# A state-space layer and two dense layers on eight cores: other banks for the exponents, a third buffer for w_out, and transfers in another order

### What is the reference?

```python
def mamba2_mixer(u, ...):
    zxbcdt = einsum('bld,ed->ble', u, in_proj_w)
    z, xBC, dt = split(zxbcdt, ...)
    xBC = silu(causal_conv(xBC) + conv_b)
    x, Bm, Cm = split(xBC, ...)            # 32 heads of 64, state of 128
    dt = softplus(dt + dt_bias)
    dA = exp(dt * -exp(A_log))
    def step(h, (dA, dt, B, x, C)):
        h = h * dA + dt * B (x) x
        return h, h . C
    y = scan(step) + D * x
    y = rmsnorm(y * silu(z), ssm_norm_w)
    return einsum('ble,de->bld', y, out_proj_w)

xn = layernorm(x)
h = xn + mamba2_mixer(rmsnorm(xn, norm_w), ...)
h = h + down(silu(gate(rmsnorm(h))) * up(rmsnorm(h)))      # inner size 2752
x = x + h + ffn(xn)        # silu(gate) * up, then down; int32 weights / 127, inner size 3072
```

### What was edited?

It does six things. The exponent products 3, 5 and 6 of the scan go into banks of `pair`, which are free at that time, and the waits follow. VectorE's sum of the scan's output (`tail`) and its second copy of y^T (`yt_out(1)`) stand between `score(4)` and `score(5)`, no longer behind `score(5)`. The first half of the scores is made a unit earlier and copied ahead of the chain of the decays on VectorE, with ScalarE's logarithm two units earlier. w_out comes through three buffers. The loads of x for the dense layer wait for weight slices. Group 4 of the weights is issued ahead of the down weights.

```diff
-           cv("s_ws1", OFF["R_E"] + 16 * CW * 2, [128, DM], F32)]
+           cv("s_ws1", OFF["R_E"] + 16 * CW * 2, [128, DM], F32),
+           cv("s_ws2", rs + 12288, [128, DM], F32)]
+    WSB = [0, 2, 1, 0, 2, 1, 0, 2, 1, 0, 2, 1, 0, 1, 0, 1]
...
     def wout_load(e, f):
-        if f >= 2:
-            e.wait_ge(s_wo, f - 1)
-        e.dma_start(wst[f % 2][:, :], w_out[ts(f), :]).then_inc(s_wl[f % 2], 16)
+        b = WSB[f]
+        if b in WSB[:f]:
+            e.wait_ge(s_wo, f - WSB[:f][::-1].index(b))
+        e.dma_start(wst[b][:, :], w_out[ts(f), :]).then_inc(s_wl[b], 16)
...
             wout_load(e, 0)
+            wout_load(e, 1)
             e.wait_ge(p_g, 2)
             e.wait_ge(p_b, 2)
-            for f in range(1, 4):
+            for f in range(2, 13):
                 wout_load(e, f)
             e.wait_ge(p_pd, 2)
+            e.wait_ge(s_wo, 11)
             for a in range(2):
                 x_weigh(e, 0, a)
-            for f in range(4, 16):
+            for f in range(13, 16):
                 wout_load(e, f)
...
-                    if v in (14, 16):
-                        q = (v - 14) // 2
+                    if v in (13, 16):
+                        q = (v - 13) // 3
...
             e.tensor_copy(T3[:, 0:TQ], La[:, :]).then_inc(p_v, 1)
+            e.wait_ge(b_si, n_sil[(1, 17)])
+            e.memset(Ll[96:99, :], 1.0).then_inc(p_one, 1)
+            e.tensor_tensor(bass.AP(diagD, 0, [[DIN, 128], [128, 16], [1, 128]]),
...
+            e.wait_ge(a_tr, 48)
+
+            def scores_out(q):
+                e.wait_ge(p_b, q + 1)
+                e.tensor_copy(B_tok[:, ts(q, 1024)], PT[:, :]).then_inc(p_bv, 1)
+                e.tensor_copy(G[:, ts(q, 1024)], P1[:, :]).then_inc(p_gv, 1)
+
+            scores_out(0)
             e.wait_ge(p_a, 1)
...
-            e.wait_ge(b_si, n_sil[(1, 17)])
-            e.memset(Ll[96:99, :], 1.0).then_inc(p_one, 1)
...
-            for q in range(2):
-                e.wait_ge(p_b, q + 1)
-                e.tensor_copy(B_tok[:, ts(q, 1024)], PT[:, :]).then_inc(p_bv, 1)
-                e.tensor_copy(G[:, ts(q, 1024)], P1[:, :]).then_inc(p_gv, 1)
+            scores_out(1)
...
-                if v == 14:
+                if v == 12:
                     e.wait_ge(p_v, 5)
                     e.activation(Db[:, :], Db[:, :], AF.Ln).then_inc(p_a, 1)
                     e.activation(gs[:, :], bass.AP(La, Q - 1, [[TQ, 128], [Q, 4]]),
                                  AF.Exp).then_inc(p_a, 1)
+                if v == 14:
                     e.wait_ge(p_v, 9)
...
+        XK = [PS[:, :], PS[:, :], PS[:, :], pair[0][:, 0:512], PS[:, :], pair[0][:, 512:1024],
+              pair[1][:, 0:512], PS[:, :]]
...
                         e.wait_ge(s_y, 2 * NCH)
+                        e.wait_ge(f_w0[0], 32)
                         ffn_x(e, xf_dram, 1, f_x2[1])
                         e.wait_ge(s_sq, NCH)
-                        ffn_x(e, xf_dram, 2, f_x2[2])
...
-                    if c > 1 or j:
+                    if j in (3, 6):
+                        e.wait_ge(s_hh, 2 * (c - 1) + (1 if j == 3 else 2))
+                    elif j in (4, 7):
+                        e.wait_ge(s_ex, 8 * c + j - 1 - (j == 7))
+                    elif j in (1, 2) or (j == 0 and c > 1):
                         e.wait_ge(s_ex, 8 * c + j)
-                    exponents(e, c, j, PS[:, :])
+                    exponents(e, c, j, XK[j])
...
                 def zz(c, a):
                     e.wait_ge(s_hb, 2 * c + a + 1)
+                    if c:
+                        e.wait_ge(s_ex, 8 * c + 6 + a)
...
                         score(4)
-                        score(5)
                     if po:
                         tail()
                     if live:
                         yt_out(1)
                     if nxt:
+                        score(5)
                         score(6)
...
-                            e.activation(E[j // 2][:, ts(j % 2, 512)], PS[:, :],
+                            e.activation(E[j // 2][:, ts(j % 2, 512)], XK[j],
...
+            e.wait_ge(f_u, 16 * 3)
+            group(0, 4, 0, 0, w_g2, w_u2, INTER2)
 
             for p in range(2):
                 e.wait_ge(h_to[p], 16 * (NTIL // 2))
...
-            for g in (4, 5):
-                e.wait_ge(f_u, 16 * (g - 1))
-                group(0, g, g % 2, 0, w_g2, w_u2, INTER2)
+            e.wait_ge(f_u, 16 * 4)
+            group(0, 5, 1, 0, w_g2, w_u2, INTER2)
...
-            ffn_x(e, xf_dram, 3, f_x2[3])
+            for j in (2, 3):
+                e.wait_ge(f_w0[j], 32)
+                ffn_x(e, xf_dram, j, f_x2[j])
```

More of the change, by code:

```diff
@@ L236, in build @@
     p_b, p_bv, p_gd = sem("p_b"), sem("p_bv"), sem("p_gd")
-    p_sel, p_dD, s_wl, s_wo = sem("p_sel"), sem("p_dD"), [sem("s_wl0"), sem("s_wl1")], sem("s_wo")
+    p_sel, p_dD, s_wl, s_wo = sem("p_sel"), sem("p_dD"), [sem(f"s_wl{b}") for b in range(3)], sem("s_wo")
     p_rl, s_rl, s_hb = sem("p_rl"), [sem("s_rl0"), sem("s_rl1")], sem("s_hb")
@@ L780, in _ @@
             e.tensor_copy(T3[:, 0:TQ], La[:, :]).then_inc(p_v, 1)
+            e.wait_ge(b_si, n_sil[(1, 17)])
+            e.memset(Ll[96:99, :], 1.0).then_inc(p_one, 1)
+            e.tensor_tensor(bass.AP(diagD, 0, [[DIN, 128], [128, 16], [1, 128]]),
+                            bass.AP(c_ident, 0, [[128, 128], [0, 16], [1, 128]]),
+                            bass.AP(c_dcol, 0, [[16, 128], [1, 16], [0, 128]]),
+                            ALU.mult).then_inc(p_dD, 1)
+            e.wait_ge(a_tr, 48)
[4 more added lines that the diff above has]
+            scores_out(0)
             e.wait_ge(p_a, 1)
@@ L830, in _ @@
             for f in range(16):
-                e.wait_ge(s_wl[f % 2], 16 * (f // 2 + 1))
+                e.wait_ge(s_wl[WSB[f]], 16 * (WSB[:f].count(WSB[f]) + 1))
                 e.wait_ge(b_mm, UN[(1, "z", f, 1)] + 1)
-                e.tensor_scalar(wout[:, ts(f, DM)], wst[f % 2][:, :], c_ssmcol[:, f:f + 1], None,
+                e.tensor_scalar(wout[:, ts(f, DM)], wst[WSB[f]][:, :], c_ssmcol[:, f:f + 1], None,
                                 ALU.mult).then_inc(s_wo, 1)
```

### What does the profiler show before the change?

The page is one execution under the profiler, slowest core; times in us unless marked ns, Lnnn a source line. Parts: engine busy times, 40 slices in busy tenths (PEclk is TensorE's granted clock), DMA queues, the critical chain, the costliest instruction groups (busy, mean ns, idle before and its releaser), DMA issues.

```text
span 1937.6 us, 25457 instructions; the slowest of 8 cores (1918.8 to 1937.6 us)
## 1 busy us (share of the span) xinstructions
PE 1723.5 (89%) x9522; PEld 825.3 (43%) x9522; DVE 846.0 (44%) x980; ACT 614.4 (32%) x819; POOL 389.4 (20%) x254
## 2 busy tenths in 40 slices
PE   1579897999897888888899983999999999999999
PEld 1235554444443444444344441444444444444443
DVE  4389866799526888884133330221111211111111
ACT  2234774666354565563133320110000111111000
POOL 3540672240124343341000010000000000001221
PEclk9789998999897999999999996999999999999999
DMA  7823230212462222216735229018226621112444
GB/s 159 152 65 99 92 115 33 40 27 71 130 212 87 89 78 78 89 67 153 136 56 121 105 59 149 14 31 228 98 98 124 104 44 16 29 17 74 163 163 141
DMA packets 91986, 184.57 MB, mean 95 GB/s; under 512 B 19566, under 2 KB 49518, under 8 KB 90650
## 3 DMA queue, kind: packets, MB, share of 16 engines
q1 hardware_dynamic: 39210, 126.19, 19.4%
q0 software_dynamic: 50784, 56.49, 18.3%
q10 hardware_dynamic: 1872, 0.27, 0.1%
HBM read 185.21 MB, written 42.73 MB: 118 GB/s over the span
## 4 chain that ended last, share of the span: by engine, by line
PE 58%; DMA 4%; ACT 4%; issue 2%; DVE 1%; POOL 0%; ACTq 0%; DVEq 0%; POOLq 0%; SPq 0%
PE P L1550 32%; PE P L1572 17%; DMA F_w<-w_u 4%; PE P L1167 3%; ACT s_E L1337 1%; PE PS L254 1%; ACT s_x L1366 1%; PE PS L256 1%; DVE s_xn L1266 1%; PE P L1135 1%; ACT s_Hb L1345 1%; PE P L1141 1%; PE PT L1109 1%; PE P L1144 1%; ACT s_xn L1326 1%
## 5 line engine op out<-in xcount | busy, mean ns | idle before, releaser
L1550 PE MATMUL P<-F_x,F_w 128*128 128x512 bf16 (+1 forms) x2944 | 644.6, 382 | 50.9 <-DMA F_w<-w_u 48.1
L1550 PEld LDWEIGHTS P<-F_x,F_w 128*128 128x128 bf16 (+1 forms) x2944 | 288.1, 98 | 400.2 <-issue 62.5
L1643 DVE TENSOR_TENSOR F_h<-F_h,P 128x512 bf16<-128x512 bf16 (+1 forms) x184 | 126.5, 688 | 543.4 <-PE P L1550 511.1
L1604 ACT ACTIVATE F_h<-P 128x512 bf16<-128x512 f32 (+1 forms) x184 | 109.7, 596 | 701.3 <-PE P L1550 701.2
L1572 PE MATMUL P<-F_wd,F_h 128*128 128x512 bf16 x1024 | 226.4, 380 | 0.0
L1653 DVE SCALAR_TENSOR_TENSOR F_io<-P,F_io 128x1024 f32<-128x1024 f32 x32 | 39.2, 1225 | 282.9 <-PE P L1572 282.9
L1572 PEld LDWEIGHTS P<-F_wd,F_h 128*128 128x128 bf16 x1024 | 98.8, 98 | 124.0 <-issue 6.8
L1167 PE MATMUL P<-wout,s_ynT 128*128 128x512 bf16 x512 | 128.8, 382 | 8.5 <-DVE s_xn L1266 8.5
L667 DVE SCALAR_TENSOR_TENSOR acc<-xbc,c_convw,acc 128x1024 bf16<-128x1024 bf16 x108 | 130.6, 1279 | 0.0
L262 DVE TENSOR_TENSOR s_E<-s_E,s_G 128x512 bf16<-128x512 bf16 x128 | 113.3, 904 | 30.6 <-ACT s_E L1337 28.7
L1425 POOL DMA_DIRECT2D F_w<-w_g x11 | 9.7, 878 | 552.3 <-PE P L1550 381.0
(11 more groups left out here) (201 smaller groups left out, 1768.1 us busy)
## 6 DMA issues: line engine op xcount, KB each, us to landing
stg<-x_own SPq DMA_DIRECT2D x32, 512.0 KB, 3.8
F_w<-w_g POOLq DMA_DIRECT2D x10, 1024.0 KB, 12.2
F_w<-w_u POOLq DMA_DIRECT2D x10, 1024.0 KB, 17.5
stg<-x_pre SPq DMA_DIRECT2D x16, 512.0 KB, 5.9
Wx<-w_in POOLq DMA_DIRECT2D x8, 1024.0 KB, 12.3
sz_dram<-zst SPq DMA_DIRECT2D x32, 256.0 KB, 2.5
s_ws<-w_out POOLq DMA_DIRECT2D x16, 512.0 KB, 5.1
s_sz<-sz_dram SPq DMA_DIRECT2D x16, 512.0 KB, 3.3
```

Source lines behind the costliest of these rows:

```text
L1550: mm = e.matmul(pr[0:kw, ts(j, 512)], w[:, o:o + kw], xs, start=(dc == 0), stop=(dc == NDC - 1))
L1604: e.activation(Hh[0:kw, o:o + 512], pairs[u % 3][0:kw, 0:512], AF.Silu, scale=SCL if n == 0 else 1.0).then_inc(f_si, 1)
L1643: e.tensor_tensor(Hh[0:kw, o:o + 512], Hh[0:kw, o:o + 512], pairs[u % 3][0:kw, 512:1024], ALU.mult).then_inc(f_rel, 1)
```

### What were the times without the change?

| | before |
|---|---|
| median of 3 runs | 1935.49 us (lowest 1932.22) |
| profiled execution, its own time | 1939.11 us |
| its span, slowest core (all cores) | 1937.6 us (1918.8 to 1937.6) |
| granted TensorE clock, mean by core | 0.965 to 0.970 |
| TensorE busy | 1723.5 us, 89% |
| VectorE busy | 846.0 us, 44% |
| ScalarE busy | 614.4 us, 32% |
| GpSimd busy | 389.4 us, 20% |

### What was predicted before the run?

TensorE, busy for 89% of the span, was taken to bound the kernel, with gains coming from its idle times: 39.8 + 4 + 9.3 + 6 + 15 = 74 us, from 1935.5 to 1861 us, range 1843 to 1882.

### What happened to the run time?

The kernel now needs 4.4% less time.

The kernel after takes 1847.7 us (median of 4 runs), the kernel before 1933.9 us (4 runs): a ratio of 0.956 with a 95% interval of 0.953 to 0.958, some 86 us faster. One run of each kernel lies far above its other three (2133.9 and 1920.6 us, the latter with a lower granted clock on one die); the ratio leaves it out. The forecast was 1861 us with a range of 1843 to 1882. The profiled execution after spans 1835.2 to 1845.0 us on the eight cores; that is 92.6 us less than the one shown of before on the slowest core, since the profiled execution of before was itself some 5 us above its median.

What follows compares the result with a forecast made beforehand.

Steps and rivals of the forecast that it cites:

- 39.8 us for the late group of weights: Dense layer: TensorE's wait for group 4, queued behind 8 MB of down weights, goes entirely by earlier issue; 39.8 us.
- 9.3 us for the scores: Before the scan: the wait of the scores' second half for VectorE's copy goes, the copy standing ahead of the dt chain.
- the scan's: Scan: own banks remove exponent 7's 1.04 us wait in a loop closed by ScalarE; 1.0 us a chunk, 15 us in all.
- the first slices of weights: Dense layer: of 8.3 us of waits for first weight slices, half goes with loads of x held back; 4 us.
- the 6 us forecast for w_out: End of the stage before the scan: three buffers for w_out give 6 of the 9.9 us that two-buffer loads cause.
- The last group: Dense layer: group 5 queues behind the down weights, but is needed about 56 us after issue, against some 40 us of loading.
- its 1.04 us for the banks: Scan: exponent 7 waits 1.04 us for its product; own banks take that away.
- The rival: Group 5 inherits the 39.8 us wait and VectorE, held at the sum, lengthens chunks by 2 us; about 1947 us, chance 0.01.

### Why was the prediction right, and which of its terms were wrong?

The forecast held: some 74 us less, 1861 us; measured 86 us less, 1847.7 us. Of its five terms two were right, 39.8 us for the late group of weights and 9.3 us for the scores. Three had the wrong size, and one of these, the scan's, rested on a wrong mechanism. In the profiled executions, 92.6 us apart, the scan gave 11.7 us more than forecast, TensorE's clock 7.7 us that no term had, the first slices of weights 2.2 us more, a stage that the change does not touch 3.2 us, w_out 5.3 us less, and a new wait took back 0.9 us. That the time lies in the range, 4.7 us above its lower end, is in part luck: misses in both directions took from each other, and with the 6 us forecast for w_out it would have been just under the range.

**The main cause is that the dense weights are loaded earlier and in another order, as forecast.** The largest term was a wait of 39.8 us of TensorE for the fifth group of dense weights, which the forecast put down to its place in the queue behind 8 MB of down weights; the change issues the group earlier and ahead of them. The wait is gone: all waits of TensorE for weights fell from 48.1 to 2.1 us, and the stretch from the dense layer's start to its first down product from 392.3 to 342.1 us. With the group issued late again, but ahead of the down weights, the wait was 12.3 to 15.7 us on the eight cores and the kernel took 1864.7 us, 17 us more; so of 37.6 to 40.8 us some 25 us were the place in the queue and some 14 us the late issue, which the forecast had not told apart. The last group, now queued behind the down weights, was needed 16 tiles of products later and caused no wait, as forecast. The waits for the first slices of weights fell by 6 us, not by 4.

**What the terms left out: the clock, and one new wait.** Behind a long wait TensorE's first products ran at the lower of its two clock levels (a granted clock of 0.50, 1.2 GHz). In the dense layer up to its first down product the same products took 5.1 us more before than after: 1.4 us of that behind the wait of 39.8 us, 2.0 us behind one of 7.65 us, and 1.6 us in the stretch's first 16 products (5.25 us before, 3.61 us after, each behind a wait of 2.7 us). In the z stage, behind the wait of 9.3 us, it was 2.6 us. So where the clock fell a wait cost 1.4 to 2.6 us on top of its length, and the longest one no more than the others. Against that stands a new wait of 0.9 us on the slowest core, 0.9 to 3.7 us over the eight. It is there neither before nor with the fifth group issued late again, so the early issue brings it. The likely way, which no run isolates, is that the group now loads beside the input of the tiles being normed: such a load took 13.9 us, against 7.9 us for one before.

**The scan: mechanism wrong, size too small.** The forecast said that the loop of a chunk closes through ScalarE, where an exponent waited 1.04 us for the only bank, and that the norm factor, VectorE's sum of the output and the next output products follow on it; it took 1.0 us a chunk. Measured were 1.74 us, from 20.31 to 18.57. The step that fails is the one from the norm factor to the sum: by the code the sum waits for the factor made a chunk earlier, and in the kernel after it starts before ScalarE has made the new one (`s_ssq`):

```profile
626.85 1.27 DVE L1286 SCALAR_TENSOR_TENSOR s_xn<-P,s_ssq,s_xn 128x1024 f32<-128x1024 f32 x1
627.32 0.20 ACT L1399 ACTIVATE s_ssq<-s_ssq 128x1 f32<-128x1 f32 x1
```

The loop went through VectorE: between the addition of the state and the sum of the output stood two decay products (VectorE's product of a decay matrix and the scores) that took 3.84 us together while GpSimd scaled the state; with GpSimd idle one such product takes 0.4 us. That the profile's chain leads from this exponent to the sum misled: VectorE was busy, not waiting, so the cause stood in no list of waits. The runs show it from both sides. With the new banks kept and only the order of VectorE put back, a chunk at the full clock took 20.31 us again (the kernel 1887.9 us). With the order kept and the one bank put back it took 19.48 us (1867.4 us). And in the kernel before, with only GpSimd's scaling put behind the products, they took 0.43 and 0.42 us and the chunk 19.49 us (1925.4 us). So the order gives 0.83 us a chunk by taking the slowed product out of the loop; only then is the one bank the limit, and the new banks give 0.91 us more. The forecast did say that the sum would no longer stand behind the sixth product, but gave that no price of its own; its 1.04 us for the banks was near the 0.91 us that they give once the order is changed.

The Trainium skill, page "SBUF — State Buffer", section "SBUF: two separate sides", says that VectorE and GpSimd share one pair of SBUF ports, which an instruction of either holds to its end, and that a VectorE instruction with two SBUF inputs is one that needs it against a GpSimd instruction that reads SBUF. The traces agree: the decay product has two inputs in SBUF and took 1.77 us or more beside GpSimd's scaling, which reads the state in SBUF, against 0.42 us without, while the sum, one input of which lies in PSUM, took 1.27 us beside it and 1.28 us without.

**w_out: a term taken against the wrong end.** The forecast added 9.3 us for the scores, whose second half TensorE had to wait for in the z stage, and 6 us for a third buffer of w_out, the weights that must be loaded before the scan begins. The scores' wait did vanish and the z stage ended earlier by it. But the loads of w_out, not TensorE, end this stage, and they had to be done that much sooner: the wait behind TensorE's last product fell only from 9.1 to 12.1 us on the eight cores to 5.6 to 9.2 us, and on the slowest core by 0.7 us. With two buffers put back alone it grew to 14.0 to 17.1 us and the kernel to 1857.3 us. So the third buffer is worth 7 us in that wait, about what was forecast, but most of it went into keeping up with TensorE's earlier end; without it the wait would have grown by some 5 us (the mean over the cores, 10.2 us before and 15.1 us with two buffers), about half of what the scores gave.

**The rival.** The forecast's way to a slower kernel, that the sum would hold VectorE up, with three products and the z scaling behind it, and lengthen each chunk by 2 us, did not come true: the three products took 1.08 us there, and the z scaling began 2.8 us after the sum's start, against 2.5 us before.

### What carries over to other kernels?

Before a stage's loop is put down to the wait that its list of waits shows, look at the engine that does not wait: an instruction that takes 1.8 us where its like takes 0.4 us is the first suspect, and what another engine does at the same time is worth a run: here moving GpSimd's work away brought the 0.4 us back. Two gains at the same stage end are not simply added: here the one that ended the stage earlier used up most of what the other gave. Where weights are loaded through one queue, it pays to issue them early and in the order of need; here that was worth some 39 us, about 25 for the order and 14 for the issue.

### What did the runs show of the hardware?

With the new banks, but VectorE's order put back, the kernel was slower than the scan's loop explains. Before the change TensorE was idle for 2.8 us of a chunk of 20.31 us, mostly in three short waits of at most 1.3 us each, and each of the eleven chunks between the sums of 628 and 852 us took 20.3 us at a granted clock of 1.00. With the new banks and the old order it was idle for 3.1 us, mostly in one wait of 2.57 us in every chunk. Four of twelve chunks still took 20.3 us at 1.00. The other eight took 21.7 to 23.0 us at a granted clock of 0.85 or 0.92 over the chunk. In one of 22.87 us the products behind the wait ran at 0.50 of the full clock (1.2 GHz), and eight of them took 3.57 us instead of 1.89. What decides between the two kinds of chunk, the runs do not show. The kernel took 1887.9 us, where 20.31 us for every chunk would have come to about 1874 us (1847.7 us and 15 times 1.74 us); the eight long chunks exceed 20.31 us by 16 us in all, which covers the difference. So of two schedules with nearly the same idle time in a loop, the one with the longer single wait was the slower one.
